# Attention with relative positions: the rows of a DRAM scratch are moved by one column and their pitch grows by one column

## What was changed

The pitch of a scratch row goes from 640 to 641 columns of 4 bytes. The stores write every column one place to the right. The loads start at column 128 of a slot in place of 127, and their row step goes from 639 to 640 columns. The bytes moved, the number of transfers, the semaphores and the slots stay as they are.

```diff
 RW = S + P
+RD_ROW = RW + 1
...
-                            sp.dma_start(offset_dram[r % RD_SLOTS].rearrange("(p n) -> p n", p=P)[rows, columns],
+                            sp.dma_start(offset_dram[r % RD_SLOTS].rearrange("(p n) -> p n", p=P)[rows, columns.start + 1:columns.stop + 1],
                                          offs[rows, (STEPS * b + r) % R_SLOTS, columns]).then_inc(r_written[i], 16)
...
                         pool.dma_start(bias[:, (STEPS * b + load) % BIAS_SLOTS, 0:moved(load // H)],
-                                       bass.AP(offset_dram.tensor, offset_dram.offset + load % RD_SLOTS * P * RW + P - 1,
-                                               [[RW - 1, P], [1, moved(load // H)]])).then_inc(bias_loaded[i], 16)
+                                       bass.AP(offset_dram.tensor, offset_dram.offset + load % RD_SLOTS * P * RD_ROW + P,
+                                               [[RD_ROW - 1, P], [1, moved(load // H)]])).then_inc(bias_loaded[i], 16)
...
-    offset_dram = scratch("offset_scratch", [RD_SLOTS, P * RW])
+    offset_dram = scratch("offset_scratch", [RD_SLOTS, P * RD_ROW])
```

## The program it belongs to

```python
rel_pos = jnp.arange(L)[None, :] - jnp.arange(L)[:, None] + (MAX_LEN - 1)
rel_k = relative_k[rel_pos]
scores = jnp.einsum('bhld,bhrd->bhlr', Q, K) * scale
scores = scores + jnp.einsum('bhld,lrd->bhlr', Q, rel_k)
attn = jax.nn.softmax(scores, axis=-1)
```

## Baseline

| | |
|---|---|
| Median of 3 runs | 438.93 us (436.14 to 443.76) |
| Profiled execution's own time | 431.69 us |
| Its span, slowest core (6); all cores | 429.6 us; 411.9 to 429.6 us |
| Busy, PE / DVE / ACT / POOL | 88% / 69% / 61% / 24% |
| DMA share in 60-100, 100-140, 180-220, 220-260, 260-295 us | 0.93, 0.91, 0.97, 0.94, 0.92 |
| DMA share after 320 us | 0.10 |
| First and last store issued to the scratch | 30.0 and 288.3 us |
| VectorE's multiply-add L713 held up by a load (beside its memset L711) | 5.5 us |

### Profiler output for the unedited kernel

The page is one execution under the profiler, slowest core; times in us unless marked ns, Lnnn a source line. Parts: engine busy times, 40 slices in busy tenths (PEclk is TensorE's granted clock), DMA queues, the critical chain, the costliest instruction groups (busy, mean ns, idle before and its releaser), DMA issues. The chain is left out here.

```text
span 429.6 us, 13080 instructions; the slowest of 8 cores (411.9 to 429.6 us)
## 1 busy us (share of the span) xinstructions
PE 380.0 (88%) x5157; PEld 284.7 (66%) x5157; DVE 295.0 (69%) x784; ACT 263.0 (61%) x573; POOL 102.1 (24%) x166
## 2 busy tenths in 40 slices
PE   6887777798899899999887999999994989999996
PEld 6764554476677676666665777777663855777896
DVE  5752477575687787687775778887522879989871
ACT  4455777785577678787774778774201249744630
POOL 4433111322211322322313223222000720022000
PEclk9898985579699989999896999999999999999999
DMA  7977888999979899999999898996693100000002
GB/s 205 307 230 194 240 255 264 318 241 327 304 223 297 288 294 304 284 272 295 267 328 273 293 298 266 316 300 203 187 305 126 26 0 2 3 2 0 2 24 75
DMA packets 44701, 90.67 MB, mean 211 GB/s; under 512 B 7968, under 2 KB 20384, under 8 KB 44384
## 3 DMA queue, kind: packets, MB, share of 16 engines
q1 hardware_dynamic: 34624, 57.58, 40.6%
q0 software_dynamic: 10016, 32.25, 27.8%
HBM read 49.96 MB, written 39.58 MB: 208 GB/s over the span
## 5 line engine op out<-in xcount | busy, mean ns | idle before, releaser
L713 DVE CUSTOM_DVE_ANT_0 bias<-ap_s,bias 128x512 f32<-128x512 f32 x128 | 87.8, 686 | 47.0 <-issue 40.8
L667 POOL DMA_DIRECT2D bias<-offset_scratch x128 | 68.7, 538 | 198.5 <-DMA offset_scratch<-offs 167.5
L813 ACT ACTIVATE bias<-bias,a_low 128x512 f32<-128x512 f32 x128 | 92.4, 722 | 28.2 <-DVE a_low L713 27.3
L731 DVE COPY probs_turned<-ap_t 128x512 f32<-128x512 f32 x128 | 87.9, 687 | 1.8 <-PE ap_t L887 1.8
L950 PEld LDWEIGHTS ap_rel<-probs_turned,rel_w 128*64 128x64 f32 x1792 | 65.5, 144 | 33.1 <-issue 24.6
L867 PE MATMUL ap_r<-table,q_st 64*128 64x320 f32 (+2 forms) x192 | 73.0, 431 | 14.8 <-ACT offs L794 12.6
L950 PE MATMUL ap_rel<-probs_turned,rel_w 128*64 128x64 f32 x1792 | 82.3, 236 | 2.5 <-DVE a_picked L752 1.1
L878 PE MATMUL ap_s<-k_st,q_st 64*128 64x512 f32 x128 | 70.2, 548 | 7.1 <-DVE a_low L713 7.1
L887 PEld LDWEIGHTS ap_t<-identity,bias 64*128 64x128 f32 x1024 | 60.2, 151 | 19.0 <-issue 17.3
L887 PE MATMUL ap_t<-identity,bias 64*128 64x64 f32 x1024 | 64.5, 241 | 4.3 <-DVE probs_turned L731 2.5
L796 ACT ACTIVATE offs<-ap_r 128x640 f32<-128x640 f32 x64 | 44.8, 699 | 24.1 <-PE ap_r L867 21.4
(11 more groups left out here) (184 smaller groups left out, 560.7 us busy)
## 6 DMA issues: line engine op xcount, KB each, us to landing
offset_scratch<-offs SPq DMA_DIRECT2D x192, 144.0 KB, 5.7
bias<-offset_scratch POOLq DMA_DIRECT2D x96, 256.0 KB, 6.3
offset_scratch<-offs SPq DMA_DIRECT2D x64, 112.0 KB, 4.4
bias<-offset_scratch POOLq DMA_DIRECT2D x32, 192.0 KB, 4.7
rel_w<-in_table_v SPq DMA_DIRECT2D x8, 640.0 KB, 16.1
q_st<-q_scratch SPq DMA_DIRECT2D x16, 128.0 KB, 7.0
k_st<-k_scratch SPq DMA_DIRECT2D x16, 128.0 KB, 6.6
w_raw<-in_w SPq DMA_DIRECT2D x2, 1024.0 KB, 11.1
```

What stands on the lines that cost most here:

```text
L667: pool.dma_start(bias[:, (STEPS * b + load) % BIAS_SLOTS, 0:moved(load // H)], bass.AP(offset_dram.tensor, offset_dram.offset + load % RD_ ...
L713: nc.vector.tensor_tensor_reduce(out=bias[:, place], in0=ps_s[:], in1=bias[:, place], scale=1.0, scalar=NEG, op0=ALU.add, op1=ALU.min, acc ...
L731: nc.vector.tensor_copy(probs_t[:, lb % 2, :, h].rearrange("p c (a l) -> p c a l", a=2), turned_halves.rearrange("p a c l -> p c a l")).th ...
L813: nc.scalar.activation(bias[:, place], bias[:, place], ACT.Exp, bias=low[:, place:place + 1], scale=-1.0, accum_out=sums[:, lb, h:h + 1]). ...
```

## On the chip

The kernel now needs 7.2% more time.

The changed kernel took 466.5 us (462.96 to 469.16) where the kernel before took 439.02 us (436.14 to 443.76) beside it; the ratio is 1.0719, interval 1.0653 to 1.0784. The ratio goes by the runs in which no die was slowed, so it is larger than that of the two medians, 1.063; with it the loss is about 31 us. The forecast was 436 us, in a range of 425 to 448 us.

The account below looks back on a forecast made before the run. The prediction had the DMA engines and TensorE share the limit. Loads giving back 10 us and stores taking 7 us more made a net 3 us off, so 436 us, range 425 to 448 us.

Parts of the forecast that it names:

- That DMA time reaches the end, though not one for one: From about 60 to 295 us, DMA engines nearly full (share 0.96, 140 to 180 us): DMA time only partly lengthens the kernel.
- The loads' term: Loads' queue: aligned loads give back 10 us of DMA time, half the 21 us if misalignment explained all of 0.67 us per MB.
- The stores' term: Stores to the scratch: misaligned rows take 7 us more, not 24, since a write can be passed on without its engine waiting.
- The way to the other side: Stores: writes beginning and ending inside a memory unit cost the full 24 us; loads give 10 back, half the net lands: 446 us.

## Afterwards

### Why the prediction was wrong

**The main cause.** The change moved the rows of the stores in DRAM from multiples of 256 bytes to 4 + 4p bytes past a multiple for row p, so 15 of 16 rows begin and end inside a unit of 64 bytes, and such rows cost DMA time in a stage whose DMA engines were already nearly full. With the stores' rows moved by 4 bytes alone, and the pitch and the misaligned loads kept, the kernel was slower by 7.09% (6.34% to 7.84%); the whole change made it slower by 7.19%. The DMA time of the stores' queue (the time of its packets, spread over 16 engines, mean of the cores) rose from 171.3 us to 210.7 us with that move alone and to 211.0 us with the whole change. Spread over 256 stores of 64 rows that is 39.4 x 16 / 16,384 = 0.038 us for each row, but it is not a fixed price per row. The stored rows are packets of 2,304 and 1,792 bytes. With the move alone the median of the larger ones stayed at 93 ns, the share that took more than 150 ns went from 3.4% to 25%, and the mean from 98 to 143 ns. The smaller ones went from 82 to 92 ns in the mean. Together these packets make 37 of the 39 us. Before 60 us the DMA engines were not full (a share of 0.65 to 0.76 on the eight cores from 28 to 60 us, before the change and after it). The smaller rows stored there took 90 ns in the mean before and 91 ns after the change, so there the cuts cost next to nothing.

**That DMA time reaches the end, though not one for one: right.** The stage had a DMA share of 0.96 at a granted clock of 0.96 from 140 to 180 us. After the change the share was 0.98 there, at a granted clock of 0.87, and 1.03 from 220 to 260 us; VectorE's wait for skewed loads rose from 14.1 to 51.3 us. The ratio of 1.0719 is a loss of about 31 us, for 40 us more of the stores' DMA time and 6 us of the loads', so about two thirds reached the end, where the prediction counted half. The granted clock of TensorE fell with it, from 0.92 or 0.93 to 0.90 as the median of a die; how much of the loss passes through the clock was not separated.

**The loads' term, 10 us of DMA time back: wrong, it is about nothing.** The prediction compared the two queues' us per MB and put half of their difference down to misaligned reads. With loads and stores both on multiples of 256 bytes, which leaves out the skew, the kernel took 0.9992 of the time before (0.995 to 1.0034), and the loads' queue took 115.0 us in place of 118.0. Half of 10 us would have been 1.2% of the kernel, outside that interval. The queues differ per MB for some other reason, which no run isolated. With the change the loads' queue even took more, 123.7 us, beside slower stores; with the stores moved and the loads still misaligned it took 120.4 us.

**The stores' term, 7 us more: wrong, it is 39 us, and this term made the outcome.** The reason given was that a write can be passed on without its engine waiting for the answer. For rows of whole units the trace does not speak against it: in the kernel before, the mean of a row of 2,304 bytes was 98 ns beside a median of 93. It did not hold for rows cut at both ends, of which a quarter took more than 150 ns. The side with the smaller term should have had the larger one. The way to the other side that the prediction named, a write that begins and ends inside a unit of memory, has the right condition. But it was sized with the difference between the queues, 24 us in place of the 39 measured, with 10 us given back by the loads and half of the net reaching the end. So it came to 446 us, some 20 us short, and the upper bound of 448 us lay just above it.

**What makes a stored row dear.** Rows that began and ended at a multiple of 64 bytes, the start never at one of 256, cost nothing measurable: ratio 1.0012 (0.9954 to 1.0071) and 170.9 us of the stores' DMA time. A row that started aligned and ended 4 bytes short of a multiple of 64 cost 1.0186 (1.0101 to 1.0271) and 185.1 us, although it moved fewer bytes; a row that began 4 bytes late and ended aligned cost 1.0223 (1.0083 to 1.0363) and 182.6 us. With that cut start and the source in SBUF moved by 4 bytes too (which leaves out the right skew), the DMA time was 182.0 us. So it is the end or the start of a row inside a unit at the destination that costs, and the unit is no larger than 64 bytes; whether 32 bytes would do was not tried. That the memory reads such a unit back before it writes it would explain this, but is argued and not shown: the profile counts 49.96 MB read from DRAM before and after alike, so it shows no such reads, and whether it would count them is not known.

The Trainium skill, "DMA: Bandwidth & Descriptors", Specifications, puts a read-modify-write at transfers under 512 bytes. The stored rows here are 2,304 or 1,792 bytes, so by size alone they would be free of it, and with both ends cut they cost 39 us of DMA time all the same; whether by a read-modify-write, no run shows. The same page, section "How a descriptor splits into AXI transactions", says that a descriptor which does not start on a multiple of 256 bytes fetches from the boundary below it. Here little came of that: about 3 us of DMA time for the loads from DRAM, and nothing for the stores whose source in SBUF was moved by 4 bytes as well (182.0 us beside 182.6).

**Still open.** One cut end costs 13.8 us of DMA time and one cut start 11.3 us, but both together 39.4 us, not 25.1. A row with both cuts also touches one unit of 64 bytes more than a whole row (37 against 36 for 2,304 bytes), and the stage is fuller with it; no run tells these apart. The share of larger rows above 150 ns goes the same way: 3.4% whole, 12% with a cut end, 11% with a cut start, 25% with both. Why the rows of 2,304 bytes lose more than those of 1,792, and whether what backs up is a core's own or shared by the eight cores, is open too.

### What to carry to other kernels

When a layout in DRAM can align either the writes or the reads of a skewed pass, align the writes: start and end every written row on a multiple of 64 bytes, and let the reads be misaligned, which cost no measurable time here. A move by 64 bytes was free, and a row of 576 columns was cheaper to write than one of 575 that ends inside a unit. Where the DMA engines are nearly full, as here (0.91 to 0.97 before the change), look at the addresses of each transfer as well as at its bytes, and do not read the price of a misaligned write off the rate of misaligned reads. When a queue's DMA time grows, look at the median of its packets beside the mean: here the median stood still, which points to waits of some packets and not to a slower transfer of each.

### What was not expected of the hardware

- Dropping 4 bytes from each row of 2,304 or 1,792 bytes made the stores dearer: 185.1 us of DMA time in place of 171.3, and 1.9% more for the kernel.
- Cut starts and cut ends do not add up: 11.3 and 13.8 us alone, 39.4 us together.
- Rows of 2,304 bytes cut at both ends have the same median as whole ones, 93 ns; what grows is the share above 150 ns, from 3.4% to 25%.
- The queue of the 128 loads, with 15 of 16 rows off a multiple of 64 bytes, took 118.0 us of DMA time; aligned, 115.0 us. On the write side a move by 4 bytes took 39.4 us.
